# Pair interactions of 40 fields: groups paired through mixed stacks of fields, 50 rounds in place of 53

### What does this kernel compute?

```python
e = jnp.stack([tbl_0[ids[:, 0]], ..., tbl_39[ids[:, 39]]], axis=1)
idx_i, idx_j = _pair_indices(F)          # all pairs i < j of 40 fields
t = jnp.einsum('bpe,pef->bpf', e[:, idx_i], W)
p = jnp.einsum('bpf,bpf->bp', t, e[:, idx_j])
h = p @ dense_w + dense_b                # 780 -> 16
z = (h - mu) * rsqrt(var + LN_EPS) * gamma + beta
h = concatenate([z, dense_ctx], axis=1)
h = maximum(h @ W_top1 + b_top1, 0); h = maximum(h @ W_top2 + b_top2, 0)
y = h @ W_top3
```

### What was edited?

- The rounds are laid out anew. Groups are paired, (0,1) to (8,9). The pairs inside two paired groups are done in two rounds that use two mixed windows: one with two fields of the first group and two of the second, one with the fields in turn. There are 50 rounds of four units each (200 units) in place of 53 rounds (210 units).
- The mixed windows are filled by six DMAs of SyncE for each pair and block, from the windows of the groups. They are issued behind SyncE's start-up loads; VectorE waits for them. There are places for two pairs.
- The wide group 5 is looked up in block 3 as well as in block 0, so block 3 gathers one group less.
- Rounds of lookup bites, one-hot work, transposes and MLP stages are placed anew; block 3 has its own places.
- Filler products on TensorE between the stages of the last MLP, written to a PSUM slot no longer read.
- `selector` and `first_ids_h` share the space of `a2`.

```diff
-WIDE_BLOCKS = (0,)
+WIDE_BLOCKS = (0, 3)
...
+PAIRED = tuple((g, g + 1) for g in range(0, GROUPS, 2))
...
-    return [((g, w),) * GROUP for w in range(g)]
...
-ROUNDS = (sum((cross(g) for g in range(1, 4)), []) + inside_four(0, 1, 2, 3) +
-          sum((cross(g) for g in range(4, 8)), []) + inside_four(4, 5, 6, 7) +
-          cross(8) + inside(8) + cross(9) + inside(9))
+    return [((g, w),) * GROUP for w in range(g - g % 2)]
+
+
+def paired(n):
+    a, b = PAIRED[n]
+    x, y = mixed(n, 0), mixed(n, 1)
+    return [((a, x), (a, b), (a, x), (a, b)), ((b, y), (b, y), (b, b), (a, a))]
+
+
+ROUNDS = (cross(2) + paired(0) + cross(3) + paired(1) + cross(4) + cross(5) + paired(2) + cross(6) + cross(7) + paired(3) +
+          cross(8) + cross(9) + paired(4))
...
+BITES_LAST = spread_out(0, WIDE_GROUP, 0, (3,) * 10)
...
+MLP_LAST = {12: "center", 13: "variance", 16: "normalize", 18: "up_0", 20: "up_1", 22: "up_2", 24: "up_3",
+            26: "middle_0_0", 28: "middle_0_1", 30: "middle_0_2", 32: "middle_0_3",
+            34: "middle_1_0", 36: "middle_1_1", 38: "middle_1_2", 40: "middle_1_3", 43: "out"}
...
+            def mix(b, n):
+
+                at = len(PAIRED) * b + n
+                wait_for_window(sp, b, PAIRED[n][0])
+                wait_for_window(sp, b, PAIRED[n][1])
+                if at >= 2:
+                    before, m = divmod(at - 2, len(PAIRED))
+                    sp.wait_ge(multiplied, HALVES * (NR * before + LAST_ROUND[mixed(m, 1)] + 1))
+                first, second = (window(b, g) for g in PAIRED[n])
+                x, y = (window(b, mixed(n, which)) for which in range(MIX_WINDOWS))
+                done = mixed_in[at % 2]
+                sp.dma_start(x[0:2 * E, :], first[0:2 * E, :]).then_inc(done, 16)
+                sp.dma_start(x[2 * E:P, :], second[2 * E:P, :]).then_inc(done, 16)
+                for s in range(GROUP):
+                    rows = slice(s * E, (s + 1) * E)
+                    sp.dma_start(y[rows, :], (second if s % 2 else first)[rows, :]).then_inc(done, 16)
...
-            for q in range(HOT_GROUPS + 2, len(LOOKUPS)):
-                load_hot_ids(q)
-                if LOOKUPS[q] == (BLOCKS - 1, 1):
+            for b in range(BLOCKS):
+                for n in range(len(PAIRED)):
+                    mix(b, n)
+                    for q in ids_loaded_after(b, n):
+                        load_hot_ids(q)
+                if b == 1:
                     load_context(2)
...
+                for pair in pair_first_used(i):
+                    at = len(PAIRED) * b + pair
+                    dve.wait_ge(mixed_in[at % 2], 16 * (2 + GROUP) * (at // 2 + 1))
...
+            def keep_running(cols):
+
+                pe.matmul(t_ps[:, SLOTS - 1, 1, 0:cols], w_sb[:, 0:P], w_sb[:, 0:cols], start=True, stop=True)
...
+                keep_running(3 * LN)
                 center(b)
+                keep_running(LN)
                 average(b)
+                keep_running(BS)
+                keep_running(BS)
                 pe.wait_ge(last_z_ready, 1)
```

More of the change, by code:

```diff
@@ L46, with mixed @@
 HOT_IDS_P = len(SMALL) * BATCH // HOT_IDS_N
-def cross(g):
-    return [((g, w),) * GROUP for w in range(g)]
[L56 to L63, removed]
-ROUNDS = (sum((cross(g) for g in range(1, 4)), []) + inside_four(0, 1, 2, 3) +
-          sum((cross(g) for g in range(4, 8)), []) + inside_four(4, 5, 6, 7) +
-          cross(8) + inside(8) + cross(9) + inside(9))
-NR = len(ROUNDS)
[L70 to L75, removed]
+PAIRED = tuple((g, g + 1) for g in range(0, GROUPS, 2))
+MIX_WINDOWS = 2
+MIX_PLACES = 4
+def mixed(pair, which):
+    return GROUPS + MIX_WINDOWS * pair + which
+def cross(g):
+    return [((g, w),) * GROUP for w in range(g - g % 2)]
[5 more added lines that the diff above has]
+          cross(8) + cross(9) + paired(4))
+NR = len(ROUNDS)
+FIRST_ROUND = {g: min(i for i, units in enumerate(ROUNDS) for u in units if g in u)
+               for g in range(mixed(len(PAIRED), 0))}
+LAST_ROUND = {g: max(i for i, units in enumerate(ROUNDS) for u in units if g in u)
+              for g in range(mixed(len(PAIRED), 0))}
+UNITS = GROUP * NR
 HALVES = 2
@@ L80 @@
 CONTRACT_LAG = 2
-PIECES = (0, 3, 13, 24, 38, NR)
-DW_PIECES = (0, 3, 24, NR)
+PIECES = (0, 3, 12, 23, 36, NR)
+DW_PIECES = (0, 3, 23, NR)
 LN = BS // QUADS
@@ L100, in act_made @@
     if k == WIDE_GROUP:
-        return (1, 3, 5, 6, 8, 9)
-    return () if b == 0 else tuple(range(7 if b == 1 else 6))
+        return (0, 1, 2, 3, 4, 6, 8) if b else (0, 2, 3, 5, 7, 9)
+    return () if b == 0 else tuple(range(7 if b == 1 else 5 if k == 0 else 6))
 def spread_out(ahead, k, first, sizes):
@@ L115, in at_rounds @@
     return [(i, (ahead, k, c)) for i, c in zip(places, made, strict=True)]
[L118 to L130, removed]
@@ L131 @@
-EQUALS_FIRST = (at_rounds(0, WIDE_GROUP, (0, 1, 3, 5), (0, 2, 4, 7)) + at_rounds(1, 0, (15,), (7,)) +
-                at_rounds(1, 1, (27,), (7,)) + at_rounds(1, 2, (39,), (7,)))
[L133 to L140, removed]
@@ L141 @@
-NORM_AFTER = 5
+BITES_FIRST = {**spread_out(0, WIDE_GROUP, 3, (3, 3, 4, 4, 4, 4, 4, 4)),
+               **spread_out(1, 0, 12, (2, 2, 2, 2, 3, 2, 2, 2, 2, 3, 2)),
+               **spread_out(1, 1, 24, (2, 2, 2, 2, 3, 2, 2, 2, 2, 3, 2)),
+               **spread_out(1, 2, 36, (2, 2, 2, 2, 3, 2, 2, 2, 2, 3, 2))}
+BITES_LATER = {**spread_out(1, 0, 0, (2, 3, 3, 2, 3, 3, 2, 3, 3)),
+               **spread_out(1, 1, 30, (2, 3, 3, 2, 3, 3, 2, 3, 3)),
+               **spread_out(1, 2, 39, (2, 3, 3, 2, 3, 3, 2, 3, 3))}
@@ new lines @@
+BITES_LAST = spread_out(0, WIDE_GROUP, 0, (3,) * 10)
+SQUARES_AHEAD = (at_rounds(2, 0, (41, 42, 44, 45, 47), (0, 1, 2, 3, 4)) +
+                 at_rounds(1, WIDE_GROUP, (41, 42, 44, 45, 47), (0, 1, 2, 3, 4)))
+SQUARES_FIRST = (at_rounds(0, WIDE_GROUP, (0, 1, 3, 4, 6, 7), act_made(0, WIDE_GROUP)) +
+                 at_rounds(1, 0, (9, 10, 12, 13, 15, 16, 18), act_made(1, 0)) +
+                 at_rounds(1, 1, (19, 21, 22, 24, 25, 27, 28), act_made(1, 1)) +
+                 at_rounds(1, 2, (30, 31, 33, 34, 36, 37, 39), act_made(1, 2)) + SQUARES_AHEAD)
@@ new lines @@
+SQUARES_LATER = (at_rounds(1, 1, (2, 4, 6, 8, 21, 23), act_made(2, 1)) +
+                 at_rounds(1, 2, (31, 33, 34, 36, 37, 39), act_made(2, 2)) +
+                 at_rounds(0, WIDE_GROUP, (2, 4), (6, 8)) + SQUARES_AHEAD)
+EQUALS_FIRST = (at_rounds(0, WIDE_GROUP, (3, 4, 6, 7), (1, 4, 6, 8)) + at_rounds(1, 0, (15,), (7,)) +
+                at_rounds(1, 1, (27,), (7,)) + at_rounds(1, 2, (39,), (7,)))
+EQUALS_LATER = (at_rounds(1, 0, (0, 2, 4), (5, 6, 7)) + at_rounds(1, 1, (21, 23), (6, 7)) +
+                at_rounds(1, 2, (40, 42), (6, 7)) + at_rounds(0, WIDE_GROUP, (1, 4, 6), (5, 7, 9)))
@@ new lines @@
+TURNS_FIRST = {2: 3, 5: 4, 14: 6, 21: 7, 29: 8, 37: 9}
+TURNS_LATER = {1: 3, 5: 4, 9: 5, 16: 6, 22: 7, 30: 8, 38: 9}
+WIDE_LOW_AFTER = 1
+MLP_LATER = {10: "center", 11: "variance", 14: "normalize", 16: "up_0", 17: "up_1", 18: "up_2", 19: "up_3",
+             20: "middle_0_0", 21: "middle_0_1", 22: "middle_0_2", 23: "middle_0_3",
+             24: "middle_1_0", 25: "middle_1_1", 26: "middle_1_2", 27: "middle_1_3", 29: "out"}
+MLP_LAST = {12: "center", 13: "variance", 16: "normalize", 18: "up_0", 20: "up_1", 22: "up_2", 24: "up_3",
+            26: "middle_0_0", 28: "middle_0_1", 30: "middle_0_2", 32: "middle_0_3",
+            34: "middle_1_0", 36: "middle_1_1", 38: "middle_1_2", 40: "middle_1_3", 43: "out"}
@@ L142 @@
+NORM_AFTER, NORM_AFTER_LAST = 13, 15
 LATER_ROWS_AFTER = 8
@@ L155, in bites, with mlp_after, norm_after @@
 def bites(b):
-    places = BITES_LATER if b else BITES_FIRST
-    return {i: (b + ahead, *bite) for i, (ahead, *bite) in places.items() if b + ahead < BLOCKS}
+    places = BITES_LAST if b == BLOCKS - 1 else BITES_LATER if b else BITES_FIRST
+    return {i: (b + ahead, *bite) for i, (ahead, *bite) in places.items()}
+def mlp_after(b):
+    return {} if b == 0 else MLP_LAST if b == BLOCKS - 1 else MLP_LATER
+def norm_after(b):
+    return NORM_AFTER_LAST if b == BLOCKS - 1 else NORM_AFTER
 LOOKUPS = [(0, k) for k in range(HOT_GROUPS)] + [bites(b)[i][0:2] for b in range(BLOCKS) for i in sorted(bites(b))
@@ L193, in misc_order @@
                 order.append(("hot", *bites(b)[i][0:2]))
-            if b and MLP_AFTER.get(i) in MISC_FILLS:
-                order.append((MLP_AFTER[i], b - 1))
+            if mlp_after(b).get(i) in MISC_FILLS:
+                order.append((mlp_after(b)[i], b - 1))
     return order + [("center", BLOCKS - 1), ("out", BLOCKS - 1)]
@@ L204, in groups_first_used, with pair_first_used, ids_loaded_after @@
     return [g for g in range(GROUPS) if FIRST_ROUND[g] == i]
+def pair_first_used(i):
+    return [n for n in range(len(PAIRED)) if FIRST_ROUND[mixed(n, 0)] == i]
+def ids_loaded_after(b, n):
+    places = {1: 5, 2: 6, 3: 7, 4: 8} if b == 0 else {1: 6 + 3 * b, 3: 7 + 3 * b, 4: 8 + 3 * b}
```

(69 more changed lines are left out.)

### Where does the old version spend its time?

How to read it: one execution, slowest core, us unless ns; L and a number is a source line. 1 busy time by engine, 2 the same in 40 slices (tenths; PEclk the granted TensorE clock), 3 DMA queues, 4 the chain that set the end, 5 groups by cost and what they waited for, 6 DMA issues and landing times.

```text
span 618.5 us, 11700 instructions
## 1 busy us (share of the span) xinstructions
PE 596.5 (96%) x5012; PEld 171.8 (28%) x5012; DVE 549.7 (89%) x519; ACT 293.6 (47%) x206; POOL 413.5 (67%) x437
## 2 busy tenths in 40 slices
PE   3979999999999999999999999999999999999978
PEld 0422222222222322222222222222323232222222
DVE  4989899999999998889999998889999998889971
ACT  4589499989165923553942943534700101000002
POOL 6777777777777777777777777777777777730000
PEclk9979999999999999999999999999999999999998
DMA  5597002112000200100200100000000000000000
GB/s 136 159 247 189 15 15 48 33 29 48 16 13 14 49 14 14 48 15 15 50 15 14 48 15 14 14 14 15 14 14 14 14 15 13 14 9 1 1 0 1
DMA packets 24410, 22.06 MB, mean 36 GB/s; under 512 B 7820, under 2 KB 23388, under 8 KB 24360
## 3 DMA queue, kind: packets, MB, share of 16 engines
q1 hardware_dynamic: 9784, 13.63, 8.6%
q0 software_dynamic: 13824, 7.11, 7.0%
q10 hardware_dynamic: 752, 0.60, 0.4%
HBM read 21.23 MB, written 0.07 MB: 34 GB/s over the span
## 4 chain that ended last, share of the span: by engine, by line
PE 95%; DVE 2%; DMA 1%; issue 1%; ACT 0%; SPq 0%; DVEq 0%
PE t_ps L768 42%; PE h_ps L781 34%; PE misc_ps L751 10%; PE misc_ps L801 3%; PE t_ps L751 2%; PE t_ps L801 1%; PE misc_ps L826 1%; PE misc_ps L811 1%; DMA products<-in_tbl 1%; DVE products L647 1%; PE t_ps L846 0%; PE misc_ps L796 0%; DVE one_hot L629 0%; DVE products L614 0%; DVE hot_parts L619 0%
## 5 line engine op out<-in xcount | busy, mean ns | idle before, releaser
L647 DVE TENSOR_TENSOR products<-t_ps,windows 128x1024 f32<-128x1024 f32 (+1 forms) x424 | 489.7, 1205 | 42.1 <-PE t_ps L768 38.7
L459 POOL DMA_INDIRECT x_rows<-in_cold_rows,ids_sb x432 | 412.8, 956 | 131.6 <-issue 131.0
L768 PE MATMUL t_ps<-windows,w_sb 32*128 32x512 f32 x1680 | 284.6, 641 | 4.9 <-DVE products L647 4.1
L781 PE MATMUL h_ps<-products,dw_sb 128*16 128x512 f32 x1680 | 223.5, 599 | 0.0
L768 PEld LDWEIGHTS t_ps<-windows,w_sb 32*128 32x128 f32 x1680 | 92.6, 183 | 142.0 <-issue 75.6
L496 ACT ACTIVATE one_hot<-hot_ids_h,vectors_sb 125x2048 bf16<-125x2048 f16 x63 | 125.3, 1989 | 8.6 <-PE misc_ps L751 8.5
L502 ACT ACTIVATE one_hot<-one_hot 125x2048 bf16<-125x2048 bf16 x63 | 120.3, 1910 | 1.8
L751 PE MATMUL misc_ps<-one_hot,hot_parts 125*32 125x512 bf16 x960 | 73.9, 389 | 3.6 <-DVE hot_parts L619 3.6
L781 PEld LDWEIGHTS h_ps<-products,dw_sb 128*16 128x16 f32 x1680 | 27.7, 94 | 161.7 <-issue 93.4
L751 PEld LDWEIGHTS misc_ps<-one_hot,hot_parts 125*32 125x32 bf16 x960 | 28.7, 99 | 70.3 <-issue 59.5
L509 ACT ACTIVATE windows<-misc_ps 128x512 f32<-128x512 f32 x11 | 6.6, 596 | 78.6 <-PE misc_ps L751 59.8
(11 more groups left out here) (45 smaller groups left out, 100.7 us busy)
## 6 DMA issues: line engine op xcount, KB each, us to landing
x_rows<-in_cold_rows,ids_sb POOLq DMA_INDIRECT x432, 2.3
hot_ids_h<-hot_ids_dram SPq DMA_DIRECT2D x10, 512.0 KB
products<-in_tbl SPq DMA_DIRECT2D x12, 125.0 KB
w_sb<-in_w_rows SPq DMA_DIRECT2D x1, 960.0 KB
dw_sb<-in_dw SPq DMA_DIRECT2D x4, 228.0 KB
w_sb<-in_w_rows SPq DMA_DIRECT2D x1, 896.0 KB, 13.6
w_sb<-in_w_rows SPq DMA_DIRECT2D x1, 704.0 KB, 10.2
dw_sb<-in_dw SPq DMA_DIRECT2D x4, 168.0 KB, 9.1
```

The costliest lines, as they stand in the source:

```text
L459: pool.indirect_dma_start(x_rows[:, g - HOT_GROUPS, t, :], None, cold_rows[:, :], bass.IndirectOffsetOnAxis(ap=rows_sb[:, b, g - HOT_GROUP ...
L647: dve.tensor_tensor(products[:, m % RING, at, :], t_ps[:, m % SLOTS, at, :], factor, ALU.mult).then_inc(multiplied, 1)
L768: last = pe.matmul(t_ps[:, m % SLOTS, s % 2, :], w_sb[s * E:(s + 1) * E, i * P:(i + 1) * P], window(b, ROUNDS[i][s][0])[s * E:(s + 1) * E, ...
L781: last = pe.matmul(h_ps[QUAD * s:QUAD * s + D, :], dw_sb[:, UNITS_BEFORE[i] + at, :], products[:, m % RING, s % 2, :], start=(i == 0), sto ...
```

### How long did it take before?

| what | value |
|---|---|
| time, median of three runs (range) | 621.9 us (621.22 to 622.9) |
| profiled execution: time / span | 620.49 us / 618.5 us |
| busy: TensorE / VectorE / ScalarE / GpSimd | 596.5 / 549.7 / 293.6 / 413.5 us |
| chain that ended last: PE / DVE / DMA | 95% / 2% / 1% |
| products L647, 424 of them: busy, idle before | 489.7 us, 42.1 us (38.7 released by L768) |
| first products L768, 1680 records | 284.6 us |
| contraction L781, 1680 records | 223.5 us |
| first and last L768 | start at 33.6 and 595.2 us |
| 600 to 619 us: TensorE busy, granted clock | 13.19 us, 0.82 |

### Faster or slower?

Faster: a run takes 1.0% less time than it did.

The changed kernel took 616.01 us (median of four, 613.83 to 616.48) against 621.81 us before: a ratio of 0.9898, 95% interval 0.987 to 0.9925. The profiled execution took 616.25 us with a span of 614.3 us. It is faster by about 6 us, under half of what was forecast, and 616.01 lies a hair outside the stated range.

What follows compares the result with a forecast made beforehand. The prediction took the kernel to be bound by rounds almost equally loading TensorE (2.05 us) and VectorE (2.30 us): 621.9 - 26 + 4 - 3 - 2 + 17 = about 611, set at 609 us, range 597 to 616.

Steps and rivals of the forecast that it cites:

- Twelve rounds fewer: All four blocks: 53 rounds become 50 in each, every dropped round worth 2.05 to 2.30 us, about -26 us.
- The stall at the start: Rounds 2 and 3: mixed-stack copies queue behind start-up loads; interaction stands about 16 us, lower clock perhaps 1 more, +17.
- Later stacks hidden by four or more rounds of lead: Mixed stacks after the first should cost nothing; strongest way to slower: nineteen late by about 1.5 us each, +28 us.
- The wide lookup in block 3: Block 3: ten bites add 6.5 us of TensorE, VectorE's slower pace hides a quarter microsecond in each, +4 us.
- MLP stages spread over every second round: MLP stages among the rounds: spreading them over every second round gives back some 3 us.
- Filler products in the tail: Tail, where the granted clock was 0.82: filler products on TensorE give back about 2 us.
- The last step, from 611 to 609 us: Whole kernel: the summed time of about 611 us lowered to 609 because the first stall may be shorter.
- forecast sum of -10: Whole kernel: terms -26, +4, -3, -2 and +17 us, taking 621.9 to about 611 us.

### Why was the prediction half right?

The forecast was faster, 609 us (597 to 616); the measured time was 616.01 us against 621.81 before. The direction held and the gain was less than half the forecast one. The main cause of the small gain is a stall of 18.2 us at the start: the copies that fill the first mixed stack were issued behind the start-up loads, landed at 61 us, and VectorE and then TensorE stood still for them. With the copies of the first two pairs alone moved ahead of the later loads the kernel took 597.92 us. That stall was forecast. What the forecast had wrong is the spreading of the MLP stages over every second round, which it counted as a gain of 3 us and which cost 1.7.

Point by point, with spans of the profiled executions:

- **Twelve rounds fewer, forecast -26 us: right in kind, the size not settled.** With both early pairs block 0 was 5.7 us shorter than before in one profile and 9.0 in another, in which TensorE's clock rose sooner (the second is of the run that also undid two parts of block 3, which do not touch block 0). Blocks 1 and 2 gave 5.95 and 5.60 us, and block 3 gives 6.0 if its two other terms (3.4 and 1.7 us, below) are taken out of its 0.92. That is 23.2 to 26.6 us, 1.94 to 2.21 a round, near TensorE's 2.05 us a round. The forecast took the middle of TensorE's 2.05 and VectorE's 2.30. That the terms of block 3 add up is assumed: in the run that undid them together, GpSimd's gathers hid it.
- **The stall at the start, forecast +17 us: right in cause, and in size as far as the profiles tell.** It was put down to copies that SyncE issues behind its start-up loads and that land near 60 us, while VectorE wants them near 44. VectorE stood from 42.8 to 60.99 us. (It was ready sooner than forecast: what it multiplied at 40 us before the change was the first half of its second round and not a second half.) With both pairs early block 0 ended 16.65 us sooner than in the changed kernel in one profile and 19.97 in another; by the medians the kernel took 18.1 us less. The step was read from three facts of before: SyncE's order of issue, its last start-up issue ending at 44.5 us, and a DMA share of 0.88 over 40 to 60 us. The Trainium skill (DMA: Bandwidth & Descriptors, section "Queues, rings and completion order") says that on each DMA engine "descriptors are consumed in ring order"; no run here shows a single queue's order. That the copies had to wait for the end of the traffic is not shown either: with the first pair moved ahead they were used 8.1 us after their last issue at a DMA share of 1.07, against 8.3 us in the changed kernel. What is shown is the cost of the late and slow issue.
- **Later stacks hidden by four or more rounds of lead: right for the changed kernel, by luck.** It had no second wait for copies. Yet with only the first pair moved up the second pair came 6.23 us late: in the changed kernel it was hidden by the first stall, which put its issue off to 64.04 us, when the loads had landed, and not by its lead.
- **The wide lookup in block 3, forecast +4 us: about right.** Without it block 3 was 3.4 us shorter.
- **MLP stages spread over every second round, forecast -3 us: the step that failed, in sign.** The forecast gave no row for it; the thought was that VectorE's slower pace hides the stages. With the stages back in consecutive rounds and the norm two rounds earlier, block 3 took 129.48 us in place of 131.15: spreading cost 1.7 us. With the ring of three PSUM slots a stage cost VectorE 0.80 us of idle time in every second round against about 0.55 in each. That a round can't lend its slack to the next through so few slots fits this, but the number of slots was not varied.
- **Filler products in the tail, forecast -2 us: right, a little small.** The tail shrank by 2.69 us: from 19.84 at a granted clock of 0.83 to 17.15 at 1.00. The layer of 64 matmuls took 7.07 us in place of 8.78. The change does nothing else to the tail, but no run left the fillers out alone. By the Trainium skill (TensorE: Matmul & The Clock Gate, section "Part 1: The HAM clock gate") an idle TensorE runs at 1.2 GHz and a busy one at 2.4; both levels are in these traces, 0.50 in the stall and 1.00 in the filled tail. The busy level can come late: in one run with both pairs early TensorE was busy from 45 to 50 us and still at 0.50.
- **The last step, from 611 to 609 us, rested on no row.** It allowed for a shorter stall, and the stall was not shorter.

Rounds and stall together made -6.6 us (forecast -9), the wide lookup +3.4, the spread stages +1.7 and the tail -2.7. That is -4.2 us, the change of the profiled span (618.5 to 614.3). It must come out so, as the parts are cut from one span; runs of their own stand behind the stall, the lookup and the stages. Against the forecast sum of -10, spreading accounts for 4.7 us of the difference and rounds with stall for 2.4; the lookup and the tail give 1.3 back.

### What carries over to other kernels?

A new dependence costs what stands ahead of it in the issue order it joins: look where the engine that issues it is at that moment. Removing the first late transfer can uncover the next one behind the same traffic, as here, so move the whole group. Where two engines are nearly balanced over a short ring of buffers, count the waits round by round, not by averages; and a part that looks like pure cost, here the second wide lookup, may be what keeps a slow serial engine off the path once the rest is fast.

### What did the runs show of the hardware?

- Six copies of 512 KB in all, SBUF to SBUF, took SyncE 7.6 us to issue amid the start-up loads (from 45.08 us) and 3.7 us once the loads had landed (from 64.04 us). Busy DMA engines alone don't explain it: with the first pair moved ahead the same six took 3.8 us at a DMA share of 1.03, against 1.02 in the slow issue. What else slowed it stays open.
- Even the early copies were not quick: in the run with both pairs early the first pair's last issue ended at 35.16 us and VectorE could go on at 43.98 us, 8.8 us later at a DMA share of 0.88, against 8.3 us in the changed kernel.
- In the profile of the changed kernel TensorE's granted clock was 0.50 from 40 to 45 us already and stayed there through the stall; the first contraction after it took 1.84 us against 0.98 later. In two executions with the same early copies it was 0.50 and 1.00 from 45 to 50 us, and block 0 ended 3.3 us apart.
- GpSimd's gathers start 1.25 us apart (read from 349 to 365 us in the two runs with both pairs early); with the quick start and group 5 gathered in block 3, VectorE waited for them three times, 7.4 us in all.
